# Sums of the queries' squares: ones products on column quarters, and one query norm for both halves

### What is the reference?

```python
q = rmsnorm((x @ Wq + bq).reshape(B, S, 16, 128), qn_w)    # mean of squares over 128
k = rmsnorm((ctx @ Wk + bk).reshape(B, 64, 4, 128), kn_w)
v = (ctx @ Wv + bv).reshape(B, 64, 4, 128)
scores = q @ k.T / sqrt(128) + mask                        # 4 query heads share a key head
out = softmax(scores) @ v
x = x + out.reshape(B, S, 2048) @ Wo
...
def _rmsnorm(x, w, eps=1e-6):
    xf = x.astype(jnp.float32)
    var = jnp.mean(xf * xf, axis=-1, keepdims=True)
    return (xf * jax.lax.rsqrt(var + eps)).astype(x.dtype) * w
```

### What does the change do?

For each of the four query groups one product is made, with a 128 x 32 block of ones as the stationary side and the squares as the moving side (512 columns), and its result lands on its own 32 of the 128 output rows (`tile_position=(0, 32 * gq)`). The four products follow each other behind all queries and the first scores. ScalarE copies the bank to `sqs`, and four products with `sqs` as the stationary side and four columns of the identity (0, 32, 64, 96) as the moving side pick one row of each quarter and put the sums on the partitions again, behind the second scores. There is one query norm for all 16 columns instead of one for each half; ScalarE takes all four squares first, and VectorE masks the second half's scores ahead of the first half's normalisation.

```diff
+        sqs = U[:, H * P:(H + HG) * P]
...
-            def query_squares(gq):
-
-                if gq % 2 == 0:
-                    claim(("ssq", gq // 2), (done["rq_v"], gq // 2 + 1))
-                pe.wait_ge(done["sq"], gq + 1)
+            def query_squares():
+                k = claim("ssq", (done["sqs"], 1))
+                for gq in range(NKV):
+                    pe.wait_ge(done["sq"], gq + 1)
+                    last = mmul(ps[32 * gq:32 * gq + 32, k, :].rearrange("p (b i) -> p b i", b=B), ones[:, 0:32],
+                                sq[:, :, HG * gq:HG * gq + HG, :].rearrange("p b j q -> p b (j q)"), start=True, stop=True, tile_position=(0, 32 * gq))
+                last.then_inc(mm["ssq"], 1)
+
+            def query_sums():
+                pe.wait_ge(done["sqs"], 1)
+                k = claim("sums", (done["rq_v"], 1))
                 for b in range(B):
-                    last = mmul(ps[:, bank[("ssq", gq // 2)], gq * B + b:gq * B + b + 1], sq[:, b, HG * gq:HG * gq + HG, :].rearrange("p j q -> p (j q)"),
-                                ones[:, 0:1], start=True, stop=True)
-                if gq % 2:
-                    last.then_inc(mm["ssq"], 1)
+                    last = mmul(ps[:, k, 0:NKV * B].rearrange("p (g b) -> p b g", b=B)[:, b, :], sqs[:, b * P:(b + 1) * P], ident[:, 0:P:32], start=True, stop=True)
+                last.then_inc(mm["ssq"], 1)
...
             queries(0)
             queries(1)
-            query_squares(0)
             queries(2)
-            query_squares(1)
+            queries(3)
             pe.wait_ge(done["kT"], 1)
             scores(0)
-            queries(3)
-            query_squares(2)
+            query_squares()
             pe.wait_ge(done["kT"], 2)
             scores(1)
-            query_squares(3)
+            query_sums()
             values(0)
...
-            for n in range(3):
+            for n in range(NKV):
                 query_squares(n)
+            act.wait_ge(mm["ssq"], 1)
+            copy(sqs, ps[:, bank["ssq"], :]).then_inc(done["sqs"], 1)
...
-            query_norm(0)
-            query_squares(3)
+            query_norm()
+            values_out(0)
             exponentials(0)
-            query_norm(1)
-            values_out(0)
             probs_out("p2T", "p2T", 0)
...
-            for n in range(3):
+            for n in range(NKV):
                 queries(n)
-            query_norm(0)
-            scored = masked_scores(0)
-            queries(3)
-            shifted(0, scored)
+            query_norm()
+            shifted(0, masked_scores(0))
+            scored = masked_scores(1)
             normalised("exp2", "p2", (0,))
-            query_norm(1)
-            shifted(1, masked_scores(1))
+            shifted(1, scored)
             normalised("exp2", "p2", (1,))
```

More of the change, by code:

```diff
@@ L375, in decoder @@
                  "kvc", "krr", "wql", "WVO", "mask0", "sum", "xT", "ql", "rope", "sub0", "exp0", "p0", "p0T", "latT",
-                 "s4_exp", "s4_rot", "s4_sin", "s4_taps", "k2", "s4m", "dmat", "plane", "sign", "wout", "gate", "hT", "kw", "kv2", "v2", "k2_r", "kT", "qh", "sq", "rq_v", "rq", "sc2", "sub2", "exp2",
+                 "s4_exp", "s4_rot", "s4_sin", "s4_taps", "k2", "s4m", "dmat", "plane", "sign", "wout", "gate", "hT", "kw", "kv2", "v2", "k2_r", "kT", "qh", "sq", "sqs", "rq_v", "rq", "sc2", "sub2", "exp2",
                  "p2", "p2T", "oT", "f_w", "f_q", "fT", "f_out"]
@@ L1217, in attended, with query_norm @@
                 last.then_inc(done["oT"], 1)
-            def query_norm(n):
-                act.wait_ge(done["rq_v"], n + 1)
-                rsqrt(smx[:, 3, 8 * n:8 * n + 8], smx[:, 3, 8 * n:8 * n + 8], 0.0).then_inc(done["rq"], 1)
+            def query_norm():
+                act.wait_ge(done["rq_v"], 1)
+                rsqrt(smx[:, 3, :], smx[:, 3, :], 0.0).then_inc(done["rq"], 1)
             def exponentials(n):
@@ L1636, in queries, with query_norm @@
                    par("bq")[:, hs].unsqueeze(2).unsqueeze(3).to_broadcast([P, HG, B, Q]), ALU.add).then_inc(done["qh"], 1)
-            def query_norm(n):
-                dve.wait_ge(mm["ssq"], n + 1)
-                ts(smx[:, 3, groups(n)], ps[:, bank[("ssq", n)], groups(n)], 1.0 / HD, ALU.mult, RMS_EPS, ALU.add).then_inc(done["rq_v"], 1)
+            def query_norm():
+                dve.wait_ge(mm["ssq"], 2)
+                ts(smx[:, 3, :], ps[:, bank["sums"], 0:NKV * B], 1.0 / HD, ALU.mult, RMS_EPS, ALU.add).then_inc(done["rq_v"], 1)
             def masked_scores(n):
-                dve.wait_ge(done["rq"], n + 1)
+                dve.wait_ge(done["rq"], 1)
                 dve.wait_ge(mm["s2"], n + 1)
```

### What does the profiler show before the change?

How to read it: one execution, slowest core, us unless ns; L and a number is a source line. 1 busy time by engine, 2 the same in 40 slices (tenths; PEclk the granted TensorE clock), 3 DMA queues, 4 the chain that set the end, 5 groups by cost and what they waited for, 6 DMA issues and landing times.

```text
span 176.3 us, 3676 instructions; the slowest of 8 cores (171.9 to 176.3 us)
## 1 busy us (share of the span) xinstructions
PE 146.1 (83%) x1442; PEld 106.7 (61%) x1442; DVE 117.5 (67%) x263; ACT 86.9 (49%) x189; POOL 49.2 (28%) x135
## 2 busy tenths in 40 slices
PE   0277949997999999869999999999899999799020
PEld 0276648553458785338985474977749996588000
DVE  0699999359899979988498537974543177500753
ACT  2354892289998888731214414442557324631101
POOL 3300882049888300049884010000004000000000
PEclk9996975999999999999999999999999999999955
DMA  4999997598991000399996740000000000000000
GB/s 139 269 285 339 253 140 132 160 316 244 157 156 22 4 4 0 84 296 321 241 187 131 283 197 4 0 4 0 0 4 2 0 4 0 0 0 0 0 2 30
DMA packets 5681, 19.41 MB, mean 110 GB/s; under 512 B 896, under 2 KB 1984, under 8 KB 5184
## 3 DMA queue, kind: packets, MB, share of 16 engines
q1 hardware_dynamic: 3936, 14.79, 27.0%
q0 software_dynamic: 1728, 4.39, 16.1%
HBM read 23.44 MB, written 0.13 MB: 134 GB/s over the span
## 4 chain that ended last, share of the span: by engine, by line
PE 51%; DVE 23%; DMA 8%; ACT 7%; SPq 5%; issue 4%; DVEq 0%; ACTq 0%
PE ps L427 12%; PE ps L493 9%; DMA U<-in_w_ukT 8%; SPq L409 5%; PE ps L455 5%; PE ps L856 4%; DVE arena L1421 3%; PE ps L528 3%; ACT arena L912 3%; DVE arena L1270 3%; PE ps L837 2%; PE ps L700 2%; PE ps L725 2%; DVE arena L1267 2%; PE ps L826 2%
## 5 line engine op out<-in xcount | busy, mean ns | idle before, releaser
L915 ACT ACTIVATE arena<-ps 128x512 f32<-128x512 f32 (+3 forms) x33 | 15.3, 522 | 15.4 <-PE ps L706 7.2
L912 ACT ACTIVATE arena<-arena 128x512 f32<-128x512 f32 (+3 forms) x25 | 15.3, 624 | 10.3 <-DVE arena L1267 5.1
L455 PE MATMUL ps<-arena,cdiag 128*128 128x512 f32 x32 | 15.6, 631 | 0.0
L1718 POOL DMA_DIRECT2D rep<-in_idx x12 | 7.3, 613 | 28.4 <-DVE arena L1270 18.6
L493 PE MATMUL ps<-arena,dmat 128*32 128x384 bf16 (+2 forms) x264 | 14.2, 341 | 0.5 <-DVE arena L1270 0.5
L1270 DVE TENSOR_SCALAR arena<-rep,consts 128x1536 bf16<-128x1536 bf16 (+2 forms) x21 | 12.9, 649 | 1.9 <-PE ps L493 1.8
L1421 DVE SCALAR_TENSOR_TENSOR arena<-arena,params 128x512 f32<-128x512 f32 x18 | 12.8, 766 | 0.0
L504 PE MATMUL ps<-identb 128*128 128x128 bf16 x70 | 5.8, 256 | 7.8 <-POOL causalb L1712 7.8
L1702 POOL TENSOR_TENSOR arena<-arena 128x512 f32<-128x512 f32 (+1 forms) x3 | 2.8, 933 | 32.7 <-ACT arena L912 30.3
L912 ACT ACTIVATE arena<-ps,params 128x256 f32<-128x256 f32 (+1 forms) x16 | 7.5, 525 | 7.4 <-PE ps L455 3.9
L1702 POOL TENSOR_TENSOR s<-s 128x16 f32<-128x16 f32 (+2 forms) x42 | 10.6, 271 | 1.7
(11 more groups left out here) (276 smaller groups left out, 350.5 us busy)
## 6 DMA issues: line engine op xcount, KB each, us to landing
w_o<-in_w_o SPq DMA_DIRECT2D x2, 2048.0 KB, 9.6
arena<-in_w_q SPq DMA_DIRECT2D x1, 2048.0 KB, 19.1
rep<-in_idx POOLq DMA_DIRECT2D x4, 384.0 KB, 15.2
rep<-in_idx POOLq DMA_DIRECT2D x4, 345.0 KB, 9.9
rep<-in_idx POOLq DMA_DIRECT2D x4, 343.0 KB, 8.7
arena<-in_w_in SPq DMA_DIRECT2D x2, 644.0 KB, 8.6
arena<-in_x SPq DMA_DIRECT2D x2, 512.0 KB, 8.0
U<-in_w_uqT SPq DMA_DIRECT2D x1, 768.0 KB, 9.3
```

Of the source, the lines that this page charges most:

```text
L455: last = mmul(ps[:, k, :].rearrange("p (b t) -> p b t", b=2), cdiag[:, DIAGS.index(c), q, :], xpre[:, c, :, q:q + S], start=(q == 0), stop ...
L912: return nc.scalar.activation(out_, in_, func, **kw_)
L915: return nc.scalar.activation(out_, in_, ACT.Copy)
L1718: g_.dma_start(reps[r][32 * q:32 * q + 32, :, :], src).then_inc(load_rep[r], 16)
```

### How long did it take before?

| what | before |
|---|---|
| time of the profiled execution | 178.14 us |
| its span, slowest core (core 5) | 176.3 us |
| spans of the 8 cores | 171.9 to 176.3 us |
| mean granted TensorE clock of core 5 | 0.947 |
| busy TensorE / VectorE / ScalarE | 146.1 / 117.5 / 86.9 us |

### What did the forecast say?

The prediction took TensorE to bound the kernel where the change acts. A softmax 3.3 us later for TensorE alone gave 181.0 us, and 1.8 us for half clock made it 182.8 us, range 179.8 to 185.5.

### Did it help?

The edit cost 4.0% of the run time.

| | before | after |
|---|---|---|
| time, median | 178.70 us (5 runs) | 185.43 us (184.44 to 185.69, 5 runs) |
| ratio to before | | 1.040 (95% interval 1.035 to 1.045) |
| profiled execution: time, slowest core's span | 178.14, 176.3 us (core 5) | 185.45, 183.6 us (core 2) |
| spans of the 8 cores | 171.9 to 176.3 us | 175.9 to 183.6 us |
| granted clock of the slowest core | 0.947 | 0.917 |

The time of the whole kernel moves with the moment at which a core reaches the changed stage (125.7 to 131.3 us in the profiled execution after, 126.4 to 130.8 before). Before, it is 45.5 to 45.8 us on all eight cores.

A forecast was written before the change was run, and what follows sets the result against it.

The forecast's parts named there:

- a late softmax: First half's softmax waits for all queries and sums; transposes, second values, attention and output come 3.3 us later, giving 181.0 us.
- the term for half clock: After TensorE's idle wait, half clock for some 6 us doubles about 1.5 to 3 us of products; counted as 1.8 us.
- TensorE is relieved of 1.5 us: Query sums on TensorE: four groups, 3.2 us, give way to sums of some 0.95 us and a selection of 0.8.
- That gain is off the path: The 1.5 us saved on TensorE does not count, as the softmax now waits for queries, sums, copy, second scores and selection.
- VectorE's first product starts 4.4 us later, the probabilities 4.2, TensorE 3.3: First half's softmax: VectorE starts at 145.75 us, probabilities come at about 151.7; 0.9 us of slack leaves TensorE 3.3 later.
- The second half's masking ahead of the first normalisation: On VectorE, the second half's two passes now stand ahead of the first normalisation, losing 0.7 us.
- TensorE idles for 4.8 us and its clock falls: Ahead of the probabilities' transposes TensorE idles from 146.9 to 151.7 us; half clock was expected to follow.

### Why was the prediction right in direction and short in size?

The change makes the kernel slower: 185.43 us against 178.70, a ratio of 1.040 (1.035 to 1.045); two more samples gave 1.028 and 1.033. Forecast were 182.8 us (179.8 to 185.5), slower: 5.1 us over the 177.67 known then, a ratio of 1.029, made of 3.3 us for a late softmax and 1.8 for half clock. Measured was 6.7 us more than before, and a time at the upper end of the range. The direction and the path were foreseen; the term for half clock was not sized rightly.

The main cause is that the first half's softmax now waits for the one query norm of all queries, and it costs twice: TensorE's next work starts 3.3 us later on every core, and behind the 4.7 us wait its clock is at half (1.2 instead of 2.4 GHz), which costs another 1.4 to 5.2 us. Times here count from the transposes of the layer input ahead of the queries; from there to the end of a core's span is called its stretch, 45.5 us before. With the first half freed of that wait, the norm of that half left out and TensorE's instructions the same, the kernel took 175.88 us, 0.991 of before (0.984 to 0.999), at full clock in this stage.

Step by step:

- *TensorE is relieved of 1.5 us.* Right, at 1.4: four groups of sums of 0.79 to 0.84 us, 3.2 in all, gave way to 1.00 and 0.86 us. The forecast that four quarters take little more than one product of 0.91 us held. The Trainium skill, "TensorEngine Tiling (Array Packing)", Key Properties, states that tiles work independently and can run products in parallel; the trace agrees, with four products of 512 columns in 1.00 us.
- *That gain is off the path.* Right. TensorE ended the first values at 16.0 us instead of 17.6 and then waited for the probabilities.
- *VectorE's first product starts 4.4 us later, the probabilities 4.2, TensorE 3.3.* Right: the first product starts at 14.93 us instead of 10.56 (4.4 later), the last one ends at 20.68 instead of 16.69 (4.0), and TensorE's transposes start at 20.74 instead of 17.43 (3.3). The second half's masking ahead of the first normalisation was put at 0.7 us of this; VectorE began the sum of the exponentials 0.58 us after ScalarE had made them, where it was 0.03 before.
- *TensorE idles for 4.8 us and its clock falls.* Right: 4.72 us on all eight cores, and the clock fell on all eight. The Trainium skill, "TensorE: Matmul & The Clock Gate", section "HAM oscillation", describes the same: a wait between bursts throttles the array and the next burst starts cold. The trace agrees: in the profiled run the clock went from 1.00 to 0.50 within the wait. In two later executions it fell up to 0.5 us after the wait on five of sixteen cores.
- *The half clock costs 1.8 us.* This step failed. It was sized as one number from one earlier dip on one core, taken as some 6 us (the clock was low there for 6.8). In the profiled execution half clock lasted 3.4 us on four cores, costing 1.4 to 1.7, and 13.6 to 13.7 us on the other four, costing 5.0 to 5.2. A long one lay on the slowest core: its stretch grew by 8.2 us, from 45.5 to 53.7 (3.3 late, 5.2 slow, 0.3 gained at the end). It had reached the stage 0.9 us earlier than the slowest core before, which leaves the 7.3 us by which the span grew. That a long one falls on the slowest core is partly chance: in two later profiled executions of the changed kernel the slowest core had the short one, costing 1.6 to 1.8, near the forecast, and their ratios were 1.028 and 1.033, near the forecast's 1.029. The term should have been a range, from 1.4 to 5.2 us.

That the clock, and not some other property of the late start, makes the second loss was tried directly: with 70 spare products in the wait the clock stayed at 1.00, the probabilities were as late as ever, and the stretch was 48.6 us on every core, 3.1 over before. Beside the change on one chip that kernel took 181.53 us against 184.31. By these medians half clock makes about half of the loss of 5.6 us over before's 178.69. The ratios, 1.033 (1.010 to 1.056) and 1.007 (0.996 to 1.019), would give it more, and their intervals overlap, so its share of the whole time is not sharp. The stretch is the sharper measure: 3.1 us over before on every core with the clock up, and 4.5 to 8.2 us with half clock.

With the sums taken by the sixteen one-column products of the kernel before, in the place of the quarter products, and still one norm, the kernel took 186.99 us (1.063, from 1.048 to 1.079): the single late norm is bad with either form of the sums, and the quarter products are the better of the two.

What stays open is why the clock came back after 3.4 us on one core and after 13.7 on another that ran the same instructions. The record shows only what the length goes with, over the 24 cores of three executions of the changed kernel:

| when the clock fell | half clock lasted | cost | cores |
|---|---|---|---|
| from 0.69 us before to 0.50 us after work resumed | 3.4 us | 1.4 to 1.8 us | 11 |
| 0.74 to 1.54 us before | 13.6 to 13.7 us | 4.8 to 5.2 us | 8 |
| 1.88 to 2.61 us before | 6.8 us | 2.1 to 2.2 us | 5 |

No run set that moment on purpose, so that it is the cause is not shown.

### What carries over to other kernels?

When a change makes the bottleneck engine's work shorter by gathering several small results into one, ask what waited for the first of them: here 1.4 us of TensorE time were bought with a softmax that starts 4.4 us later. An idle stretch on TensorE (3.0 and 4.7 us here) has a second price, the half clock behind it, and it differs from core to core and from run to run (1.4 to 5.2 us behind the same wait): with eight cores under a slowest-core metric it is to be forecast as a range up to the worst of them. Work that is needed anyway (here the second values) or, failing that, spare products in the wait bring back part of it: 180.97 us with the values moved (177.40 before on that chip), 181.53 with spare products (178.69 before), against 184.31 beside the latter.

### What was not expected of the hardware?

- After a wait of 4.72 us half clock lasted 3.4 to 13.7 us, with TensorE busy for most of it: in the profile after, between 151 and 163 us of the slowest core all but one of the two-microsecond windows show 2.00 us busy, and all show a granted clock of 0.50. With a wait of 3.00 us, and one of 0.69 behind four transposes, the clock fell on all eight cores, on five of them 0.2 to 2.3 us after the longer wait; with one of 0.81 us, and one of 0.73 behind it, it stayed up on all sixteen cores looked at.
- Sixteen one-column products in a row (four groups of some 0.8 us at full clock) were followed by half clock on all eight cores, on five during them and on three within 0.6 us, with no idle time ahead of it; in groups of four between other products, as before, they were not. "Busy" in the record is thus no guarantee of the full clock. The Trainium skill, "TensorE: Matmul & The Clock Gate", Part 1, ties the clock to how busy the array has been; here the record showed matmul and weight load busy 2.00 us of 2.00 in the two microseconds in which it fell.
- Four float32 products on column quarters, 512 columns each, ran in 1.00 us together, where one full-width product of that length takes 0.91.
